# Stacked high and low input rows for the high-weight products of a fused spectral and 3x3 convolution layer

## What was changed

The high weights now hold three taps for one input row instead of four output rows for a pair. For each input row, high parts stand in 64 of the 128 contraction rows and low parts in the other 64 (zs), so that one matmul gives (zh + zl)·wh for that row. zs is put together by four transfers inside SBUF for each bank of four rows, two from zh and two from zl, on the sync queue. The products zh·wl stay on pairs. A block's four products go from 18 matmuls each to 16, and from 3072 streamed columns each to 2560. y runs one bank further ahead (NF 3 to 4); buffers of x, vb, zh and zl are resized, and the loads of x and stores of the output move from the sync queue to ScalarE's. A product now waits for the transfers of its banks, and a low part waits until the transfers of the bank three before have landed.

```diff
--- before.py
+++ after.py
@@ -652,8 +652,9 @@
     NY = H // 4
     NG = B * NY
     NXC = H // RC
-    XU = 3
-    RING = 16
+    XU = 2
+    BANKS = 7
+    LOWS = 3
     ZW = W + 2
     PH = P
 
@@ -667,7 +668,7 @@
     NTB = 2 * NHB
     CT = C // (2 * NHB)
     HH = H // 2
-    NF = 3
+    NF = 4
     Y0, S0, CV = 0, 2, 4
     x_v = x.rearrange("b (n r) (p j) c -> b n p j r c", r=RC, j=2)
     out_v = out.rearrange("b (n r) (p j) c -> b n p r (j c)", r=RB, j=2)
@@ -680,10 +681,11 @@
         th = sb("b_th", [P, H, C], F32R)
         xt = sb("b_xt", [P, XU, 2, RC, C])
         ob = sb("b_ob", [P, OB, RB, 2 * C])
-        vb = sb("b_vb", [P, 4, 2, NP, PH])
-        zh = sb("b_zh", [P, RING, NP, PH], F16)
-        zl = sb("b_zl", [P, RING, NP, PH], F16)
-        wh = [sb(f"b_wh{i}", [P, NP, 4, C], F16) for i in range(2)]
+        vb = sb("b_vb", [P, 2, 2, NP, PH])
+        zh = sb("b_zh", [P, 2 * BANKS, NP, PH], F16)
+        zl = sb("b_zl", [P, 2 * LOWS, NP, PH], F16)
+        zs = sb("b_zs", [P, BANKS, 4, NP, PH], F16)
+        wh = [sb(f"b_wh{i}", [P, NP, 3, C], F16) for i in range(2)]
         wl = [sb(f"b_wl{i}", [P, NP, 4, C], F16) for i in range(2)]
         m1 = sb("b_m1", [P, RB * C])
         wc = sb("b_wc", [P, 2, C])
@@ -709,13 +711,14 @@
         y_done, y_evac, v_sum, v_diff = map(sem, ("y_done", "y_evac", "v_sum", "v_diff"))
         m1_evac, m1_ready = sem("m1_evac"), sem("m1_ready")
         z_hi, z_lo, conv_done, out_evac = map(sem, ("z_hi", "z_lo", "conv_done", "out_evac"))
+        zs_in = [sem(f"zs_in{u}") for u in range(BANKS)]
         out_stored = [sem(f"out_stored{u}") for u in range(OB)]
         bstep, cleared = sem("bstep"), sem("cleared")
         block = ctx.enter_context(nc.Block())
 
         YG = 8
         YE = 2
-        SLOT = 4
+        SLOT = 2
         CG = NP + 1
         STEPS = 30
 
@@ -743,24 +746,41 @@
             b, kb = divmod(k, NB)
             return whens.index(kb) if b + 1 < B and kb in whens else None
 
+        def load_x(queue, m):
+            for j in range(2):
+                queue.dma_start(xt[:, m % XU, j, :, :], x_v[m // NXC, m % NXC][:, j]).then_inc(x_in[m % XU], 16)
+
+        def stacked(g):
+            return 64 * (g // BANKS) + 64
+
         @block.sync
         def _(sync):
-            def load_x(m):
-                for j in range(2):
-                    sync.dma_start(xt[:, m % XU, j, :, :], x_v[m // NXC, m % NXC][:, j]).then_inc(x_in[m % XU], 16)
+            def rows_of(t, half, first):
+                return t[C * half:C * half + C, first:first + 2, :, :].rearrange("p k v e -> p (k v e)")
+
+            def stack_high(g):
+                sync.wait_ge(z_hi, g + 1)
+                for r in range(2):
+                    sync.dma_start(rows_of(zs[:, g % BANKS], r, 2 * r), rows_of(zh, r, 2 * (g % BANKS))).then_inc(zs_in[g % BANKS], 16)
+
+            def stack_low(g):
+                sync.wait_ge(z_lo, g + 1 + SLOT)
+                for r in range(2):
+                    sync.dma_start(rows_of(zs[:, g % BANKS], 1 - r, 2 * r), rows_of(zl, r, 2 * (g % LOWS))).then_inc(zs_in[g % BANKS], 16)
 
             for u in range(OB):
                 sync.dma_start(seed[:, u, :], con_in).then_inc(out_stored[u], 16)
             sync.wait_ge(om_in, 32)
             for m in range(XU):
-                load_x(m)
+                load_x(sync, m)
+            for g in range(NF):
+                stack_high(g)
+                stack_low(g)
             for k in range(NBLK):
-                if k % 2 == 0 and k // 2 + XU < B * NXC:
-
-                    sync.wait_ge(y_done, 2 * k + 4 + YG)
-                    load_x(k // 2 + XU)
-                sync.wait_ge(out_evac, NV * (k + 1) + NV)
-                sync.dma_start(out_v[k // NB, k % NB], ob[:, k % OB, :, :]).then_inc(out_stored[k % OB], 16)
+                for g in banks_at(k):
+                    stack_high(g)
+                for g in banks_at(k):
+                    stack_low(g)
             for u in range(OB):
                 sync.wait_ge(out_stored[u], NBLK // OB * 16 + 16)
 
@@ -843,27 +863,39 @@
                 first_block, last_block = kb == 0, kb == NB - 1
                 if i == 0:
 
-                    pe.wait_ge(z_lo, 2 * k + (2 if last_block else 3) + SLOT)
+                    for g in range(2 * k + (0 if first_block else 1), 2 * k + (2 if last_block else 3)):
+                        pe.wait_ge(zs_in[g % BANKS], stacked(g))
                     if first_block:
                         pe.wait_ge(next_ready, b + 1)
                     pe.wait_ge(m1_evac, k + GIVEN)
                 else:
                     pe.wait_ge(out_evac, k * NV + i)
+                part = PARTS[i]
                 pairs = range(4 * kb - (0 if first_block else 1), 4 * kb + (4 if last_block else 5))
-
                 pairs = sorted(pairs, key=lambda q: not 4 * kb <= q < 4 * kb + 4)
-                part = PARTS[i]
-                n, total = 0, 3 * len(pairs)
-                for z, w in ((zh, wh[b % 2]), (zl, wh[b % 2]), (zh, wl[b % 2])):
-                    for pair in pairs:
-                        row = 2 * pair - 1 - RB * kb
-                        q0, q1 = max(0, -row), min(4, RB - row)
-                        last = nc.tensor.matmul(
-                            ps[:, CV + i, (row + q0) * C:(row + q1) * C],
-                            z[:, pair % RING, part, :],
-                            w[:, part, q0:q1, :].rearrange("p q o -> p (q o)"),
-                            start=(n == 0), stop=(n == total - 1), skip_group_check=True)
-                        n += 1
+                rows = range(RB * kb - (0 if first_block else 1), RB * kb + (RB if last_block else RB + 1))
+                rows = sorted(rows, key=lambda r: not RB * kb <= r < RB * kb + RB)
+                n, total = 0, len(pairs) + len(rows)
+                for pair in pairs:
+                    row = 2 * pair - 1 - RB * kb
+                    q0, q1 = max(0, -row), min(4, RB - row)
+                    nc.tensor.matmul(
+                        ps[:, CV + i, (row + q0) * C:(row + q1) * C],
+                        zh[:, (H // 2 * b + pair) % (2 * BANKS), part, :],
+                        wl[b % 2][:, part, q0:q1, :].rearrange("p q o -> p (q o)"),
+                        start=(n == 0), stop=False, skip_group_check=True)
+                    n += 1
+                for row in rows:
+                    g = (H * b + row) // 4
+                    place = row % 2 * 2 + row % 4 // 2
+                    above = row - 1 - RB * kb
+                    q0, q1 = max(0, -above), min(3, RB - above)
+                    last = nc.tensor.matmul(
+                        ps[:, CV + i, (above + q0) * C:(above + q1) * C],
+                        zs[:, g % BANKS, place, part, :],
+                        wh[b % 2][:, part, q0:q1, :].rearrange("p q o -> p (q o)"),
+                        start=False, stop=(n == total - 1), skip_group_check=True)
+                    n += 1
                 last.then_inc(conv_done, 1)
 
             for q in range(NOT):
@@ -891,11 +923,11 @@
                         if t_bank_at(k):
                             t_bank(*t_bank_at(k))
 
-        def z_slot(t, g):
-            return t[:, (2 * g) % RING:(2 * g) % RING + 2, :, :].rearrange("p k v e -> p (k v e)")
+        def z_slot(t, u):
+            return t[:, 2 * u:2 * u + 2, :, :].rearrange("p k v e -> p (k v e)")
 
         def v_slot(g):
-            return vb[:, g % 4, :, :, :].rearrange("p k v e -> p (k v e)")
+            return vb[:, g % 2, :, :, :].rearrange("p k v e -> p (k v e)")
 
         @block.scalar
         def _(act):
@@ -943,7 +975,10 @@
 
             def high_weights(bn):
                 act.wait_ge(f_ready, bn + 1)
-                nc.scalar.activation(wh[bn % 2][:, :, :, :], taps[:, :, :, :], ACT.Copy, scale=col["f"]).then_inc(next_wh_ready, 1)
+                for r in range(2):
+                    half = slice(C * r, C * r + C)
+                    last = nc.scalar.activation(wh[bn % 2][half, :, :, :], taps[half, :, r:r + 3, :], ACT.Copy, scale=col["f"][half])
+                last.then_inc(next_wh_ready, 1)
                 if bn > 0:
                     act.wait_ge(next_ready, bn)
                 for r in range(2):
@@ -973,10 +1008,14 @@
                 for s in (v_sum, v_diff):
                     act.wait_ge(s, g + 1 + SLOT)
                 if k > 0:
-                    act.wait_ge(conv_done, (k - 1) * NP + CG)
+                    act.wait_ge(conv_done, k * NP + CG)
                 if g % NY == 0:
                     act.wait_ge(f_ready, g // NY + 1)
-                nc.scalar.activation(z_slot(zh, g), v_slot(g), ACT.Copy, scale=of("rstd", g // NY)).then_inc(z_hi, 1)
+                nc.scalar.activation(z_slot(zh, g % BANKS), v_slot(g), ACT.Copy, scale=of("rstd", g // NY)).then_inc(z_hi, 1)
+
+            def store(k):
+                act.wait_ge(out_evac, NV * (k + 1) + NV)
```

(38 more changed lines are left out.)

## What the kernel has to compute

```python
x = x + spectral(groupnorm(x))      # spectral: rfft2, 64x32 kept modes times complex weights, irfft2
x = x + conv3x3(groupnorm(x), kernels)  # 32 groups of 2 channels, NHWC, pad 1
# x: (8, 256, 256, 64) float32
```

## Where the time went without the edit

| what | value |
|---|---|
| median of 3 runs | 2822.06 us (2822.01 to 2823.45) |
| profiled execution, its own time | 2822.86 us |
| span of the profile | 2821.2 us |
| PE (TensorE) busy | 2575.9 us, 91% |
| DVE (VectorE) busy | 2430.3 us, 86% |
| ACT (ScalarE) busy | 1650.6 us, 59% |
| POOL (GpSimd) busy | 1105.9 us, 39% |
| b_xt loads, issue to landing | 6.0 us for 512 KB |

### One profiled run, no edit

One profiled execution on the slowest core, in us unless ns is written; L12 is line 12 of the kernel. 1 busy time (PEld: TensorE's weight loads), 2 busy tenths in 40 slices (PEclk: granted clock), 3 DMA queues, 4 the chain that ended last, 5 costly groups with the idle time before them and its releaser, 6 DMA issues.

```text
span 2821.2 us, 78866 instructions
## 1 busy us (share of the span) xinstructions
PE 2575.9 (91%) x32683; PEld 2207.1 (78%) x32683; DVE 2430.3 (86%) x3694; ACT 1650.6 (59%) x2171; POOL 1105.9 (39%) x903
## 2 busy tenths in 40 slices
PE   5999998455469999999999999999999999999999
PEld 1434343344469999999999999999999999999998
DVE  5777777443269999999999999999999999999998
ACT  4767775111157566656666675666667566656654
POOL 3334433121124444444444444444444444444444
PEclk9999999778779999999999999999999999999999
DMA  9999997899736556555554655465555556545554
GB/s 279 340 331 309 315 304 199 269 355 349 219 90 159 144 129 153 148 132 147 143 150 123 164 138 149 125 169 137 134 151 148 137 137 158 146 126 143 128 151 113
DMA packets 1138528, 517.84 MB, mean 184 GB/s; under 512 B 540052, under 2 KB 1129876, under 8 KB 1136148
## 3 DMA queue, kind: packets, MB, share of 16 engines
q1 hardware_dynamic: 1095092, 437.54, 57.3%
q10 hardware_dynamic: 36480, 50.33, 5.9%
q0 software_dynamic: 6624, 25.17, 2.6%
HBM read 361.99 MB, written 150.99 MB: 182 GB/s over the span
## 4 chain that ended last, share of the span: by engine, by line
issue 37%; POOL 26%; PE 8%; DVE 1%; POOLq 0%; DVEq 0%; ACT 0%; ACTq 0%
POOL b_vb L1227 16%; POOL b_m L1235 10%; PE ps L861 6%; PE ps L835 1%; PE ps L829 1%; DVE b_zl L1158 0%; PE ps L809 0%; POOLq L1225 0%; DVE b_vb L1153 0%; DVE b_ob L1177 0%; DVE b_ob L1172 0%; DVE b_ob L1173 0%; DVE b_vb L1154 0%; DVE b_th L1142 0%; DVE b_wl L1117 0%
## 5 line engine op out<-in xcount | busy, mean ns | idle before, releaser
L1227 POOL TENSOR_TENSOR b_vb<-b_yb 128x512 f32<-128x512 f32 x512 | 529.1, 1054 | 1104.5 <-ACT b_yb L969 1104.5
L1158 DVE SCALAR_TENSOR_TENSOR b_zl<-b_vb,b_sc,b_zh 128x1024 f16<-128x1024 f32 x512 | 654.7, 1313 | 23.9 <-ACT b_zh L979 20.0
L861 PE MATMUL ps<-b_wh,b_zh 128*128 128x192 f16 (+2 forms) x6080 | 622.7, 239 | 6.6 <-DVE b_zl L1158 5.9
L861 PE MATMUL ps<-b_wh,b_zl 128*128 128x192 f16 (+2 forms) x6080 | 618.9, 238 | 0.0
L861 PE MATMUL ps<-b_wl,b_zh 128*128 128x192 f16 (+2 forms) x6080 | 618.6, 238 | 0.0
L979 ACT ACTIVATE b_zh<-b_vb,b_sc 128x1024 f16<-128x1024 f32 x512 | 586.7, 1162 | 45.2 <-DVE b_vb L1154 28.4
L969 ACT ACTIVATE b_yb<-ps 128x512 f32<-128x512 f32 x512 | 305.4, 598 | 501.3 <-PE ps L835 495.1
L861 PEld LDWEIGHTS ps<-b_wh,b_zh 128*128 128x128 f16 x6080 | 492.9, 98 | 64.0 <-issue 18.9
L861 PEld LDWEIGHTS ps<-b_wh,b_zl 128*128 128x128 f16 x6080 | 495.4, 98 | 23.4
L861 PEld LDWEIGHTS ps<-b_wl,b_zh 128*128 128x128 f16 x6080 | 495.2, 98 | 23.3
L1177 DVE SCALAR_TENSOR_TENSOR b_ob<-ps,b_sc,b_ob 128x512 f32<-128x512 f32 x512 | 383.1, 749 | 27.0 <-DVE b_ob L1173 0.5
(11 more groups left out here) (150 smaller groups left out, 2946.3 us busy)
## 6 DMA issues: line engine op xcount, KB each, us to landing
room<-x SPq DMA_DIRECT2D x256, 512.0 KB, 5.7
b_xt<-x SPq DMA_DIRECT2D x256, 512.0 KB, 6.0
out<-b_ob SPq DMA_DIRECT2D x256, 512.0 KB
modes_x<-a_xc POOLq DMA_DIRECT2D x8, 1024.0 KB, 5.9
room<-L_conv_w_pos_r SPq DMA_DIRECT2D x2, 4096.0 KB, 29.8
room<-L_conv_w_pos_i ACTq DMA_DIRECT2D x2, 4096.0 KB, 34.7
m_w<-L_conv_w_pos_r SPq DMA_DIRECT2D x2, 4096.0 KB, 32.4
m_w<-L_conv_w_pos_i ACTq DMA_DIRECT2D x2, 4096.0 KB, 37.0
```

Of the source, the lines that this page charges most:

```text
L861: last = nc.tensor.matmul(ps[:, CV + i, (row + q0) * C:(row + q1) * C], z[:, pair % RING, part, :], w[:, part, q0:q1, :].rearrange("p q o ...
L1158: v.scalar_tensor_tensor(z_slot(zl, g), v_slot(g), of("rstd", g // NY), z_slot(zh, g), ALU.mult, ALU.subtract).then_inc(z_lo, 1)
L1227: nc.gpsimd.tensor_tensor(vb[:, g % 4, :, 0:2, :], cols[:, :, :, 0:PH], cols[:, :, :, 1:1 + PH], ALU.subtract)\
```

## On the chip

The edit cost 33.4% of the run time.

| | us |
|---|---|
| before, median of 4 runs beside the changed kernel | 2822.76 (2822.01 to 2824.29) |
| changed, median of 4 runs | 3765.03 (3758.26 to 3776.24) |
| ratio, 95% interval | 1.3338 [1.3314, 1.3363] |

What follows compares the result with a forecast made beforehand. TensorE set the pace at 7.84 us a block, VectorE close behind at 7.65; a loop of 4.4 + 4.0 = 8.4 us, 0.5 us over in most of 256 blocks, adds about 110 us: 2930 us, range 2775 to 3120.

Steps and rivals of the forecast that it cites:

- The work saved and its floor: TensorE's products: 218 us less streaming over 256 blocks, of which VectorE's unchanged work lets 48 us be had, near 2775 us.
- The ring and its work: Loop per block from first product through m1 copy, high part and low part: 4.4 us, plus the transfer.
- The transfer, sized at 4 us: From VectorE's low part to the next block's first product: estimated 4 us, where 3.4 us would keep 7.84 a block.
- another 256 KB ahead on the queue: On the transfers' queue: the 256 KB stacked pair stands behind another 256 KB, counted within the estimated 4 us.
- 65 and 70 engine-us: DMA engines per block: added transfers bring about 65 engine-us to the existing 70, against 125 available, so transfers should queue.
- ScalarE, "held too": ScalarE, which now issues the loads, is held as transfers queue; no size given.
- The other side: Transfers inside SBUF land within 3 us, the loop hides under VectorE, about 2780 us; chance of faster 0.34.

## Review

### Why the prediction failed

The kernel went from 2822.8 to 3765.0 us, a ratio of 1.3338 [1.3314, 1.3363]. The forecast was 2930 us, 2775 to 3120: slower was right, the size was not.

**Main cause.** Each block's first product waits for the transfers of the low part (zl) that the block before has just made, and the product itself starts what leads to the next low part: ScalarE's copy of the product's PSUM bank (m1), then its rounding to the high part (zh), then VectorE's low part. This ring takes 11.5 us a block, where a block took 7.84 us. With products reading zh, so that they wait for no transfer while all transfers still run, the kernel took 3243.6 us: 521 us less. With y three banks ahead and not four, which puts one more part into the ring, it took 4022.6 us.

Counted from the kernel before, the times of the runs give this sum, in this order of taking things away (another order would part it otherwise, since queueing makes the waits and the issuing longer too):

| step | us |
|---|---|
| before | 2823 |
| shorter products, VectorE next to bind (no transfers; loads and stores issued by the sync queue: 2788) | -35 |
| loads and stores issued by ScalarE (2989) | +201 |
| the transfers issued and their traffic, without a product waiting (3244) | +255 |
| the products wait for the transfers (3765) | +521 |

The +255 us are a difference of two runs, and their cause is in part open. In the run with traffic and no product waiting, no engine was shown waiting for a landing for more than 3.5 us in 1200; VectorE was idle for 215 us, 181 of them ahead of work that waits for ScalarE, which issued loads for 2.4 us each on average, where it was 1.5 us without the stacking transfers. That the traffic lengthens the issuing fits this; no run parts the two.

**The work saved and its floor: right.** The prediction held that 0.85 us of TensorE's work a block goes away, but that VectorE, at 292.8 of 300 us busy, leaves only 48 us of the 218: 2775 us. Without transfers and with the old issuing engine the kernel took 2787.9 us, VectorE at 293.4 of 300 us.

**The ring and its work: right, while the clock is full.** 4.4 us from a product to the next low part were forecast. The timeline shows 2403.38 us for the product, 2404.69 for the copy to m1, 2405.27 for the high part, and the low part from 2406.49 to 2407.9: 4.5 us.

**The transfer, sized at 4 us: the step that failed.** The sum was a ring of 4.4 + 4.0 = 8.4 us. In the two blocks read, the way from the end of the low part to the product is 8.5 us in the block that issues a load of x, and 4.1 us in the other. In the first, 2.2 us passed until the second of the two awaited transfers was issued (2410.11) and 6.2 us until it landed (2416.34); in the other, 1.7 and 2.3 us. Over 1200 us, 11.5 less 4.4 leaves 7.1 us a block, some of it the slow clock's. The 4 us were estimated from eight 512 KB loads of the kernel before, with a median landing of 5.2 us (its loads of x took 6.0), when the DMA engines were busy 0.56 of the time. Three things are in the difference:

- Fixed time. With transfers of 8 KB for 128 KB, those of the low parts took 2.6 us to land for 4.9 and those of the high parts 3.2 for 4.1, beside the same loads and stores, and the kernel took 3304.5 us. The page "DMA: Bandwidth & Descriptors" of the Trainium skill, in "Anatomy of one DMA", gives a fixed cost of about 2.0 us, most of it the receipt of the last write, for the path that GpSimd issues. The 2.6 us for 8 KB, issued by the sync queue, lie above it.
- Issue in line. One queue issues all eight transfers of a block at about 0.6 us each, and in the code those of both banks' high parts come first. So the low part's first one, ready at 2407.9, is issued at 2409.46. The prediction counted another 256 KB ahead on the queue; it is 512 KB in four transfers, and the time of issuing them had no term.
- Queueing. Without the loads of x the stacking transfers landed in 2.4 us, in the changed kernel in 4.1 and 4.9, and the kernel took 3247.7 us. That such queueing would come had been said: 65 and 70 engine-us are 135, where a block of 7.84 us has 125. So the prediction's own numbers gave 8.4 us a block for the engines alone; the 4 us were not enlarged for it. Measured, each engine was busy 0.76 of 11.5 us in the changed kernel and 0.91 of 9.6 us without the dependence, 8.8 and 8.7 us a block. By this estimate, which takes the time that a transfer holds the engines as given, the bytes would not fit into 7.84 us whatever waits for them; no run isolates this bound.

**ScalarE, "held too": named and not priced.** The prediction said that ScalarE, which now issues the loads, is held, and gave it no time. ScalarE issues two loads of x in every second block, 2.5 to 2.9 us in the blocks read, and 5.63 us in one of the run where the DMA engines were busy 0.91 of the time. It is in the path of the next bank's copies, for which VectorE waits. Where there were no transfers, moving loads and stores back to the sync queue brought 2989.0 down to 2787.9 us. The Trainium skill, page "DMA: Bandwidth & Descriptors", section "Issuing engines are not separate DMA queues", says that the sequencer's time to start a DMA is usually small beside the DMA itself. Here it is 2.90 us for two transfers with a median landing of 7.9 us: the smaller part of the transfer, but not small beside ScalarE's work in a block, as the 201 us show. The section also says that DMAs of all issuing engines share the same 16 engines. The trace agrees: with the loads on ScalarE's queue and the stacking on the sync queue, the low parts' transfers landed in 4.9 us, and without the loads in 2.4.

**The clock: not foreseen.** After 5.45 us of idleness TensorE ran at half of its full 2.4 GHz (the granted clock was 0.50 from 2416.4 to 2418.8 us): six pair matmuls took 1.01 us for 0.60, ten row matmuls 1.47 for 0.83, and the first product reached the m1 copy after 2.33 us for 1.31. The granted clock was 0.86 in the stretch from 1500 to 1800 us, 1.00 in the kernel before. In this block the long ring thus makes the next one 1.0 us longer. No run parts this from the waits that cause it.

**The other side.** The prediction's strongest case for a faster kernel was that a landing within 3 us would hide the ring under VectorE and give 2780 us. Without the loads of x the transfers landed in 2.4 us, and the kernel still took 3247.7 us, since waiting in line and issue come on top, and the granted clock was 0.93.

Not tried: the changed kernel with its transfers but with loads of x issued elsewhere; a lead of one bank more; the low part's transfers of a block's first bank ahead of the second bank's high parts.

Nor was the link of the ring that is only an order of instructions. A high part needs the sums and differences of its columns, and the products of the block before to be done; it follows the product of its own block only because ScalarE copies m1 first. In the slow block the sums of the first bank were done at 2414.14 us, and its high part began at 2419.35, after the product of 2416.43 and its m1 copy. The high part ahead of the m1 copy would open the ring, by the code; no run shows what it gives.

### What to carry to other kernels

A transfer put between two engines' steps is a link of a ring: add up the ring (work, issue in line behind the same queue's other transfers, landing under the load as it will be) before counting the work saved. Here one bank less of slack for the consumer cost 257 us; more slack was not tried. Where a second engine stands close behind the one that is shortened, the gap between them is all there is to win: 35 us came off of the 218 us of TensorE's work that went. Moving the issue of transfers to a computing engine costs that engine the issue time. Here it was 1.5 us a load on average with the DMA engines busy 0.52 of the time and 2.4 us with them busy 0.91, and 201 us of the kernel's time in the first case.

### What the runs showed of the hardware that was not expected

- Issuing a 512 KB load in 256-byte pieces held its issuing engine for 1.4 us (median from 1500 to 2700 us, no stacking transfers), and for 2.0 us with the DMA engines busy 0.91 of the time; single ones took up to 5.2 us.
- A transfer of 8 KB inside SBUF landed in 2.6 us (low parts) and 3.2 us (high parts) beside loads and stores, one of 128 KB in 2.4 us beside stores alone, and in 4.9 us beside loads and stores.
- The DMA engines were 0.91 busy at 228 GB/s with this mix. A block's 2.2 MB held each of them for 8.7 us (0.91 x 9.6) in that run and for 8.8 us (0.76 x 11.5) in the changed kernel.
